# Preparing a third weight matrix in the gaps of the attention instead of ahead of it

### Which function is being tuned?

```python
def fp4_quant_dequant(x):
    xb = x.reshape(shape[:-1] + (shape[-1] // 16, 16))
    scale = jnp.maximum(jnp.max(jnp.abs(xb), axis=-1, keepdims=True) / 6.0, 1e-12)
    idx = jnp.searchsorted(_MID, jnp.abs(xb / scale))
    q = _GRID[idx] * jnp.sign(xb / scale) * scale
    return q.reshape(shape)
def fp4_linear(x, w):
    return jnp.einsum('bsk,nk->bsn', fp4_quant_dequant(x), fp4_quant_dequant(w))
...
h = _layernorm(x) * (1 + ca) + sa
x = x + ga * attention(h, wq, wk, wv, wo)
h = _layernorm(x) * (1 + cb) + sb
gate, y = fp4_linear(h, w_gate), fp4_linear(h, w_up)      # 2816 x 1024 each
x = x + gb * fp4_linear(silu(gate) * y, w_down)           # 1024 x 2816
```

### What was edited?

The separate preparation of W_down and its barrier are taken out, and W_down is handed to the generator as a third weight: eight groups of 128 rows, each in column slices of 1024, 1024 and 768, which makes 24 more chunks. The generator now has two slabs of 128 columns in place of one of 256, and stores every chunk by itself; before it stored every second one. In SBUF the W_down rows are now bf16 (converted by the load), before they were f32.

```diff
--- before.py
+++ after.py
@@ -197,18 +197,15 @@
         self.scope_barrier()
         self._emit_mod()
         self.scope_barrier()
-        with ExitStack() as prep_scope:
-            self._alloc_qd(prep_scope, "_p")
-            self._emit_wprep(self.wd_d, self.wdT_scr, 8, I_FFN, "d")
-        self.scope_barrier()
-
         with ExitStack() as attn_scope:
             self._alloc_attn(attn_scope)
             self._init_tables()
             self._alloc_qd(attn_scope, "_a", nsets=1)
             self._wp_store_chans = []
             self._wp_feed = self._wprep_units(
-                [(self.wg_d, self.wgT_scr, 22), (self.wu_d, self.wuT_scr, 22)],
+                [(self.wg_d, self.wgT_scr, 22, 1024),
+                 (self.wu_d, self.wuT_scr, 22, 1024),
+                 (self.wd_d, self.wdT_scr, 8, I_FFN)],
                 attn_scope)
             for s in range(NSEQ):
                 self._emit_attention(s)
@@ -357,57 +354,61 @@
         chT, chV = self.chT, self.chV
         wld = [self.sbuf("swl0", [128, 1024], BF16, sc),
                self.sbuf("swl1", [128, 1024], BF16, sc)]
-        slab = self.sbuf("ssl0", [128, 8, 256], BF16, sc)
+        slab = [self.sbuf("ssl0", [128, 8, 128], BF16, sc),
+                self.sbuf("ssl1", [128, 8, 128], BF16, sc)]
         dWq = [self.chan("sw0"), self.chan("sw1")]
-        dSl = self.chan("ss0")
-        self._wp_store_chans.append(dSl)
+        dSl = [self.chan("ss0"), self.chan("ss1")]
+        self._wp_store_chans.extend(dSl)
         chunks = []
-        for w_d, wT_scr, n_chunks in weights:
+        for w_d, wT_scr, n_rc, W in weights:
             wT_r = wT_scr.rearrange("(c p) i -> p c i", p=128)
-            chunks += [(w_d, wT_r, wc, wc == n_chunks - 1)
-                       for wc in range(n_chunks)]
+            for rc in range(n_rc):
+                for co in range(0, W, 1024):
+                    nc = min(1024, W - co)
+                    chunks.append(
+                        (w_d[rc * 128:(rc + 1) * 128, co:co + nc],
+                         wT_r[:, co // 128:(co + nc) // 128,
+                              rc * 128:(rc + 1) * 128],
+                         nc))
         qd_marks = {}
-        stored = False
+        stored = {}
 
         def load(gc):
             if gc >= 2:
                 self.wait('G', chV, qd_marks[gc - 2])
-            w_d, _, wc, _ = chunks[gc]
-            self.dma('G', wld[gc % 2][:], w_d[wc * 128:(wc + 1) * 128, :],
-                     dWq[gc % 2])
+            src, _, nc = chunks[gc]
+            self.dma('G', wld[gc % 2][:, 0:nc], src, dWq[gc % 2])
 
         load(0)
-        for gc, (w_d, wT_r, wc, is_last) in enumerate(chunks):
+        for gc, (src, dst, nc) in enumerate(chunks):
             if gc + 1 < len(chunks):
                 load(gc + 1)
             self.wait('V', dWq[gc % 2])
             buf = wld[gc % 2]
-            if gc % 2 == 0 and stored:
-                self.wait('V', dSl)
-            self._emit_qd([(buf[:, 0:512], buf[:, 0:512], 512)])
-            self._emit_qd([(buf[:, 512:1024], buf[:, 512:1024], 512)])
+            for po in range(0, nc, 512):
+                pw = min(512, nc - po)
+                self._emit_qd([(buf[:, po:po + pw], buf[:, po:po + pw], pw)])
             self.op('V', lambda E: E.engine_nop(), chV)
             qmark = chV.n
             yield
+            nt = nc // 128
             self.wait('T', chV, qmark)
             self.waitm('T', self.r_pH.guard())
-            for hc in range(8):
+            for hc in range(nt):
                 self.op('T', lambda E, b_=buf, hh=hc: E.transpose(
                     self.pH[:, hh, :], b_[:, hh * 128:(hh + 1) * 128],
-                    self.identb[:]), chT if hc == 7 else None)
+                    self.identb[:]), chT if hc == nt - 1 else None)
             self.wait('V', chT)
-            self.op('V', lambda E, o=(wc % 2) * 128: E.tensor_copy(
-                slab[:, :, o:o + 128], self.pH[:]), chV)
+            if stored.get(gc % 2):
+                self.wait('V', dSl[gc % 2])
+            self.op('V', lambda E, n=nt, sl=slab[gc % 2]: E.tensor_copy(
+                sl[:, 0:n, :], self.pH[:, 0:n, :]), chV)
             self.drain('V')
             self.r_pH.done(chV)
             qd_marks[gc] = chV.n
-            if wc % 2 == 1 or is_last:
-                wc0 = wc - (wc % 2)
-                ww = (wc - wc0 + 1) * 128
-                self.wait('Y', chV)
-                self.dma('Y', wT_r[:, :, wc0 * 128:wc0 * 128 + ww],
-                         slab[:, :, 0:ww], dSl)
-                stored = True
+            self.wait('Y', chV)
+            self.dma('Y', dst, slab[gc % 2][:, 0:nt, :], dSl[gc % 2])
+            stored[gc % 2] = True
             yield
 
     def _emit_wprep(self, w_d, wT_scr, n_chunks, W, tag):
```

### Where does the old version spend its time?

One profiled execution on the slowest core, in us unless ns is written; L12 is line 12 of the kernel. 1 busy time (PEld: TensorE's weight loads), 2 busy tenths in 40 slices (PEclk: granted clock), 3 DMA queues, 4 the chain that ended last, 5 costly groups with the idle time before them and its releaser, 6 DMA issues.

```text
span 10837.1 us, 79601 instructions; the slowest of 8 cores (10720.0 to 10837.1 us)
## 1 busy us (share of the span) xinstructions
PE 5944.9 (55%) x21080; PEld 2209.7 (20%) x21080; DVE 6867.8 (63%) x16690; ACT 1100.0 (10%) x2066; POOL 125.8 (1%) x167
## 2 busy tenths in 40 slices
PE   1045575656746576568645555555555555555555
PEld 0011121211212121222112222222222222222222
DVE  5754655546554653533267777777777777777777
ACT  0000121002300122003200000000000000000000
POOL 0000000000000000000000000000000000000000
PEclk5567676776667666666766667677776777767777
DMA  4121111211121111210110000000000000000000
GB/s 74 45 39 23 35 36 53 20 37 28 29 53 16 38 42 33 29 26 22 57 49 12 16 12 10 14 12 16 12 10 14 12 16 12 10 14 16 12 12 12
DMA packets 202411, 278.59 MB, mean 26 GB/s; under 512 B 106796, under 2 KB 142252, under 8 KB 200952
## 3 DMA queue, kind: packets, MB, share of 16 engines
q1 hardware_dynamic: 78152, 214.21, 5.9%
q0 software_dynamic: 123824, 59.29, 4.5%
HBM read 248.23 MB, written 84.51 MB: 31 GB/s over the span
## 4 chain that ended last, share of the span: by engine, by line
DVE 47%; PE 27%; DVEq 11%; issue 7%; DMA 6%; ACT 1%; POOL 1%; SPq 0%; ACTq 0%; POOLq 0%
DVEq L91 11%; PE pG L820 3%; PE pG L1030 3%; DVE qd_t_f L521 3%; PE pG L693 3%; DMA xt<-xmid_scr 2%; PE pEF L801 2%; PE pG L735 2%; PE pA L672 2%; PE pA L771 2%; DVE qd_g_f L500 2%; PE pC L796 2%; PE pH L1010 2%; DVE qd_q_f L500 2%; DVE rhs2z L727 2%
## 5 line engine op out<-in xcount | busy, mean ns | idle before, releaser
L957 PE MATMUL pA<-wgT,xqf 128*128 128x512 bf16 x1536 | 681.9, 444 | 1122.2 <-DVE hmid L989 571.6
L1030 PE MATMUL pG<-wdT,hqf 128*128 128x512 bf16 x2816 | 1049.1, 552 | 173.7 <-DVE hqf L1015 173.7
L1010 PE MATMUL pH<-identb,hq_t 128*128 128x128 bf16 x1408 | 177.8, 302 | 1128.3 <-DVEq L997 1128.3
L792 ACT ACTIVATE union<-pA 128x512 bf16<-128x512 f32 (+1 forms) x640 | 354.9, 555 | 3277.4 <-PE pA L777 1955.9
L963 PE MATMUL pC<-wuT,xqf 128*128 128x512 bf16 x1536 | 680.5, 443 | 0.0
L957 PE MATMUL pB<-wgT,xqf 128*128 128x512 bf16 (+1 forms) x1536 | 611.9, 398 | 0.0
L741 DVE COPY recipb<-pG 128x512 f32<-128x512 f32 x128 | 88.5, 692 | 818.6 <-PE pG L735 818.6
L963 PE MATMUL pD<-wuT,xqf 128*128 128x512 bf16 (+1 forms) x1536 | 605.7, 394 | 0.0
L1030 PEld LDWEIGHTS pG<-wdT,hqf 128*128 128x128 bf16 x2816 | 354.3, 131 | 812.9 <-issue 763.4
L820 PE MATMUL pG<-union 128*128 128x512 bf16 x1024 | 357.3, 526 | 194.2 <-DVE xw L835 162.6
L672 PE MATMUL pA<-union,wbuf 128*128 128x512 bf16 x1024 | 312.4, 461 | 262.6 <-DMA wbuf<-wk 95.8
(11 more groups left out here) (169 smaller groups left out, 10883.2 us busy)
## 6 DMA issues: line engine op xcount, KB each, us to landing
xt<-x SPq DMA_DIRECT2D x128, 512.0 KB, 3.9
xmid_scr<-xw SPq DMA_DIRECT2D x64, 512.0 KB, 2.9
xt<-xmid_scr SPq DMA_DIRECT2D x64, 512.0 KB, 4.2
out<-xw SPq DMA_DIRECT2D x64, 512.0 KB, 2.9
wmb<-wmod POOLq DMA_DIRECT2D x12, 1024.0 KB, 11.3
wbuf<-wq POOLq DMA_DIRECT2D x32, 256.0 KB, 6.1
wbuf<-wk POOLq DMA_DIRECT2D x32, 256.0 KB, 5.4
wbuf<-wv POOLq DMA_DIRECT2D x32, 256.0 KB, 6.1
```

The source lines that it names most:

```text
L792: E.activation(b[:, 0:n_], p[:, 0:n_], AF.Exp), chS)
L957: self.op('T', lambda E, cc=c, o=io, w=iw, p=pGt: E.matmul(p[:, 0:w], self.xqf[:, cc, :], self.wgT[:, cc, o:o + w], start=(cc == 0), stop= ...
L1010: self.op('T', lambda E, cc=c, k2=kk, hq=hqt[i]: E.transpose(pH[:, k2, :], hq[:, cc * 128:(cc + 1) * 128], self.identb[:]), chT if kk == n ...
L1030: st=(ib == 0 and c == 0), sp=lastd: E.matmul(pG[:, ha * 512:(ha + 1) * 512], self.hqf[:, k2, :], self.wdT[:, ig, ha * 512:(ha + 1) * 512] ...
```

### How fast was the old version?

| what | value |
|---|---|
| time, median of 2 runs | 10790.28 us (10770.87 to 10809.7) |
| the profiled execution's own time | 10838.62 us |
| span of the profiled core (slowest of 8) | 10837.1 us |
| spans of the 8 cores | 10720.0 to 10837.1 us |
| busy PE, DVE, ACT | 55%, 63%, 10% of the span |
| mean granted clock of TensorE, by core | 0.688 to 0.695 |

### Faster or slower?

New time over old: 0.9781, so faster.

| | before | after |
|---|---|---|
| time, median | 10790.12 us (10752.75 to 10850.03, 10 runs) | 10545.85 us (10533.74 to 10609.29, 11 runs) |
| span of the profiled core | 10837.1 us | 10562.0 us (core 6) |
| mean span of the 8 cores in the profiled run | 10769.1 us | 10539.5 us |
| busy PE, DVE, ACT | 55%, 63%, 10% | 55%, 65%, 10% |

The ratio is 0.9781, with a 95% interval of 0.9754 to 0.9807. That is 2.2% faster; the interval, 1.9% to 2.5%, has the 2% line within it. In microseconds it is 208 to 265 off 10790, and the prediction's 218 lies in it.

What follows compares the result with a forecast made beforehand. The prediction took the chip to be bound by VectorE where the change acts. Its terms, -410 + 122 + 70 = -218 us, took 10790 to 10572 us; it predicted 10570 us, range 10515 to 10625.

Steps and rivals of the forecast that it cites:

- the 2% line: Whole kernel: the forecast lay on this line; chance 0.50 faster by over 2%, 0.47 within 2%, 0.03 slower by over 2%.
- The stage ahead of the attention is wholly on the path, 410 us: W_down preparation before the attention, 111.33 to 521.16 us: nothing else runs, attention waits, so moving it removes 410 us.
- The 40 free slots cost 122 us: Third and fourth sequences: last eight feed slots cost 11.9 us, the next 32 cost 119.8 us, less 10 us: 122 us.
- The rows: Profile windows, W_o load to sequence end: 753.2 us with 32 slots fed, 741.3 with 24, 633.4 with none.
- The 10 us taken off for the narrower chunks: Fourth sequence's fed slots: five of sixteen chunks are 768 wide instead of 1024, estimated at 10 us less.
- The four chunks after the last head cost 70 us: After the last head: eight left-over units run with nothing beside them, 66 us plus 4 us for the last store.
- The FFN is untouched: FFN stage: claimed to be unaffected by the change.
- Slower by stores in smaller pieces, about 11,000 us: Feed: 68 single half-length-piece stores hold VectorE some 3 us each, no chunk hides (400 us); slower by over 2%, chance 0.03.

### Why was the prediction right?

The forecast was 10570 us with a range of 10515 to 10625; the time is 10545.85 us, ratio 0.9781 (0.9754 to 0.9807). **The main cause: preparing W_down took 408 us in which the attention had to wait; the same work done between and after the heads lengthens the program by 179 us, so about 229 us are gained.** (The work is done in 24 chunks of two units each, quantize, then transpose and store; a slot is the place after one head of the attention, where one unit is fed in.) The mean span of the eight cores fell by 229.6 us, and the median time of the slowest core by 244 us.

- *The stage ahead of the attention is wholly on the path, 410 us.* Right. The first attention's transfers start at 109.0 us in place of 517.0 us (mean of the cores), 408.0 us earlier. With the same 24 chunks done in the new form, but ahead of the attention, the kernel took 10812.17 us, 1.0015 times the kernel before (0.9983 to 1.0046). So the smaller slabs, the stores and the bf16 rows together give nothing; the gain is overlap.

- *The 40 free slots cost 122 us.* Right, as far as the runs resolve it. The fourth sequence grew by 42.4, 38.8, 18.1 and 5.5 us in its four blocks of queries, and the third's last block by 7.2 us: 112 us (means of the cores). Against the kernel with no preparation of W_down at all the same stretches are 127 us longer, so the 122 us lie between the two. The way of reading it was sound: the kernel before fed the units of W_gate and W_up into three sequences and left the fourth alone, and the difference between them was the price. The rows came from core 0, which was one of two that lagged in that run; the means of the cores would have given 12.4 and 122.7 us for the third and the fourth sequence in place of 11.9 and 119.8 us. The 10 us taken off for the narrower chunks were not tested.

- *Why a slot costs.* The prediction took the price from the rows and named no mechanism, though the account of the kernel before it says that a unit stands in front of the next head's normalization. A chunk's quantization is 16 us in VectorE's queue, and the reciprocal that the next head's normalization needs stands behind it. In the first block TensorE waits three times 12 to 15 us for that reciprocal, at every second head; over the fourth sequence that wait is 126.7 us (core 6), where it was 22.6 us with nothing fed. With the 24 chunks loaded, transposed, copied and stored in the same slots but not quantized, the wait was 23.5 us, the four blocks were within 1.1 us of the unfed ones, and the kernel took 10441.51 us. So the transposes, the PSUM tile and the stores are not the price. No run left the quantization in and moved it behind the reciprocal; that it is the order in the queue which counts is read from the trace. The Trainium skill says, on the page "PSUM — Partial Sum Buffer" under "Engine vs sequencer instructions", that VectorE's queue is strictly first in, first out; the trace agrees, with TensorE's waits of up to 14.85 us for a reciprocal that itself takes 3.35 us and stands behind the quantization.

- *A longer head hides more.* Eight units cost 42 us in the first block, whose eight heads and output projection take 122 us unfed, and 5.5 us in the last, which takes 195 us. TensorE's wait for the reciprocal grew likewise, by 41.5 us in the first block and 7.6 us in the last (core 6): in a long head TensorE is still at work while VectorE quantizes.

- *The four chunks after the last head cost 70 us.* Right: the end grew from 3.2 to 70.5 us, 67 us more. With eight slots of long heads taking two units so that none was left over, the end fell back to 3.2 us while the two blocks concerned grew by 24 us, 43 us gained in that stage. The time of the slowest core, 10529.52 us, was not clearly below that of the changed kernel, but the mean span of the cores was, in every run (at most 10510.5 us against at least 10515.7 us).

- *The FFN is untouched.* Right: 5448.6 against 5445.3 us.

- *Slower by stores in smaller pieces, about 11,000 us.* It did not happen. The median store landed 2.6 us after its issue with 256 KB in 256-byte pieces, and 3.2 us with 512 KB in 512-byte pieces. A store has two chunks' time to land, and VectorE's waits after list none for a store: ahead of its copies into the slabs it waited at most 1.5 us, and that for TensorE. The Trainium skill's page "DMA: Bandwidth & Descriptors" (Specifications) puts the smallest transfer for full rate at 512 B; the landing times, 98 against 160 KB per us, neither confirm nor refute it, since size and piece changed together (192 KB in the same 256-byte pieces took 2.3 us, 84 KB per us). On this path it is worth nothing: with the stores left in and the quantization out, the blocks took what they take unfed.

- *The 2% line.* The forecast gave nearly even chances to both sides, and the interval lies across it. The 14 us between the drop of the mean span (230 us) and that of the median time (244 us) are within the interval of 208 to 265 us. The profiled cores were less far apart after (slowest above mean 22.5 us, before 68.0 us), but two runs say little about that: over all runs with recorded cores the slowest lay 12 to 69 us above the mean after, and 14 to 77 us before. The mean span over all those runs fell from 10760.8 to 10527.7 us, by 233 us.

With no preparation of W_down at all the kernel took 10378.77 us: what is still to be had from hiding it better is at most some 170 us, or 185 us by the mean of the cores.

### What carries over to other kernels?

When work is moved into gaps, look in the trace for a stretch that is already fed and a like one that is not: their difference prices the slot, by head length if need be. Here the price was not the unit's length but how far it outlasted the work that covered it, so fill long gaps first, and count the units against the slots, because what is left over runs bare. Whether cutting the 16 us unit into shorter ones would lower the price was not tried. A long unit on an engine delays the short instruction that stands behind it: the 3.35 us reciprocal was what TensorE waited for, not the quantized weights.

### What did the runs show of the hardware that was not expected?

Two neighbouring cores can lag the other six through the attention in one run, with identical work. Before, cores 0 and 1 had spans of 10837.1 and 10836.2 us, the others 10720.0 to 10776.0 us; with W_down not quantized it was cores 6 and 7, 10457.8 and 10430.4 us against 10339.2 to 10367.8 us. In the fourth sequence before, with nothing fed, core 0 took 633.40 us at a granted clock of 0.69 and core 6 took 602.75 us at 0.79, with TensorE busy 479.85 and 450.29 us. The FFN shows none of it (5443.9 and 5447.3 us on these two cores). As the time is that of the slowest core, this put single runs up to 90 us above the mean of their cores, more than some terms above; means over cores and stage by stage were needed to read them. What makes two cores lag stays open.
